# Expert weights split by GpSimd in the last attention groups, earlier weight loads, and new instruction orders

## The diff under test

On GpSimd a new item WP makes both parts of an expert's weights, the copy and then the subtraction. It stands for experts 0, 1 and 6, at the end of GpSimd's list for the last batch item. ScalarE has copies for experts 2, 3, 4, 5 and 7, and VectorE the subtractions for the same five; GpSimd's old item W, the subtractions of experts 4 and 5, is gone. The waits for the room of the high part move into a helper of their own, room_free, as they were. SyncE issues the loads of experts 1, 0, 6, 3 and 2 inside the last batch item's list, among the stacks of its last groups, and 5, 4 and 7 in CLOSING. All orders of all engines and the assignment of the PSUM banks are new as well, in OPENING and ORDER too (not shown).

```diff
@@ LAST
     "SP": [
-        "1SQ1 1SK0 1SQ0 1SQ3 1SK1 ~~RW3 1SQ2 ~~RW2 ~DR2 1SK2 1SK3 ~DR3 2SQ0 2SQ1 2SK0 2SK2 2SK1 DR0 2SK3 1MD 2SQ2 2SQ3 3SK0",
-        "3SQ0 3SQ1 3SQ2 2MD 3SK1 ~RW1 ~RW0 3SQ3 3SK2 3SK3 3MD",
+        "~~RW2 ~~RW3 1SK0 1SQ0 1SK2 1SQ1 1SK1 1SQ3 1SQ2 1SK3 2SQ0 ~DR3 ~DR2 2SQ1 2SK0 2SK3 2SK1 2SK2 2SQ3 1MD 2SQ2 W1 W0",
+        "~RW1 W6 3SQ0 3SK0 3SQ1 ~RW0 3SQ2 3SK1 2MD 3SK2 W3 3SK3 3SQ3 W2 DR0 3MD",
...
     "ACT": [
...
-        "~RT3 3MT 2E8 2E9 2E10 2E11 2E12 2E13 2E14 ~RS1 2E15 3E0 3E1 2NM 3E2 3E3 3E4 3E5 3E6 3E7 3E8 3E9 3E10 3E11 W0 3E12",
-        "3E13 3E14 3E15 W1 3NM W6 W3 W2 W4 NE0 W5 RT0 RT1 W7",
+        "3ME15 3LN0 2E9 3MT 2E10 2E11 2E12 2E13 2E14 2E15 3E0 3E1 3E2 3E3 ~RS1 2NM 3E4 3E5 3E6 3E7 W2 3E8 3E9 3E10 3E11 3E12",
+        "3E13 3E14 3E15 3NM W3 W5 W4 W7 RT0 NE0 RT1",
     "DVE": [
...
-        "~RC1 ~RG1 2NL ~LI1 PA W0 PC 3NL W1 W6 W2 OP0 OP1 LR0 LR1",
+        "~RC1 2NL ~LI1 ~RG1 PA PC 3NL W2 OP0 LR0 OP1 LR1",
     "POOL": [
-        "C3 ~~OP2 ~~OP3 LX0 LX1 LX2 LX3 ~~LR1 ~OP0 ~OP1 ~OP2 ~LR0 ~OP3",
+        "C3 ~~OP2 ~~OP3 LX0 ~~LR1 LX1 LX2 LX3 ~OP0 ~OP1 ~OP2 ~OP3 ~LR0 WP0 WP1 WP6",
@@ CLOSING
     "SP": [
-        "~DR2 W3 W0 ~~RW3 W1 W6 ~~RW2 ~DR1 ~DR3 W2 W4 W5 W7 EB ~RW0 ~RW1 ~RW3 ~RW2",
+        "W5 ~DR1 W4 ~~RW2 ~~RW3 ~DR3 ~DR2 W7 EB ~RW0 ~RW1 ~RW3 ~RW2",
     "DVE": [
-        "~OP2 ~OP3 W3 LO0 W7 LO1 LO2 ~RS0 ~RG0 FI0 LO3 LO4 FI1 ~LR2 ~LR3 FI2 FI3 LO5 ~RC0 LO6 FI4 LO7 FI5 FI6 LO8 ~LI0 ~RS1",
+        "W3 W7 ~OP2 LO0 W4 W5 ~OP3 LO1 ~RS0 ~LR2 ~LR3 LO2 FI0 LO3 FI1 FI2 LO4 ~RG0 FI3 LO5 ~RC0 LO6 FI4 FI5 LO7 ~RS1 LO8 FI6",
...
     "POOL": [
-        "~~LR1 ~OP0 ~OP1 GA0 GA2 GA3 GA5 ~OP2 GA4 ~OP3 GA1 W4 W5 ~LR0 GA6 SE0 GA7 GA9 SE1 SE3 GA8 SE2 SE4 GA10 ~LR1 GA12",
+        "~~LR1 ~OP0 ~OP1 GA5 GA0 ~OP2 GA4 GA3 ~OP3 GA1 GA2 ~LR0 ~LR1 GA6 GA7 SE0 GA8 SE3 SE1 GA9 SE2 SE4 GA10 GA11 SE5 GA12",
...
+        def room_free(eng, n):
+            if n in (0, 1):
+                wait(eng, s["q_mm"], NG * B)
+            elif n in (2, 3):
+                wait(eng, s["st_done"], 16 * (NG * B - 1))
+                if n == 3:
+                    eng.wait_ge(s["early_ready"], 1)
+            elif n in (4, 5):
+                wait(eng, s["st_done"], 16 * NG * B)
+            elif n == 6:
+                for h in range(HG):
+                    wait(eng, q_stacked[h], 48 * NG * B)
+                    wait(eng, k_stacked[h], 48 * NG * B)
+            else:
+                wait(eng, s["pv_done"], NT * NG * B)
...
                 elif kind == "W":
                     act.wait_ge(ew_in[n], 16)
-                    if n in (0, 1):
-                        wait(act, s["q_mm"], NG * B)
...
+                    room_free(act, n)
                     nc.scalar.activation(e_hi[:, n, :, :], e_lo[:, n, :, :].bitcast(F32), ACT.Copy).then_inc(ew_hi[n], 1)
...
-                elif kind == "W":
+                elif kind == "WP":
+                    pool.wait_ge(ew_in[n], 16)
+                    room_free(pool, n)
+                    nc.gpsimd.tensor_copy(e_hi[:, n, :, :], e_lo[:, n, :, :].bitcast(F32)).then_inc(ew_hi[n], 1)
                     pool.wait_ge(ew_hi[n], 1)
                     nc.gpsimd.tensor_tensor(e_lo[:, n, :, :], e_lo[:, n, :, :].bitcast(F32), e_hi[:, n, :, :].bitcast(F32),
                                             ALU.subtract).then_inc(s["ew_lo"], 1)
```

More of the change, by code:

```diff
@@ L34 @@
     "SP": [
-        "1SQ0 1SK0 1SK1 1SQ1 ~~RW2 ~~RW3 1SQ2 1SQ3 1SK2 1SK3 ^DC0 2SQ0 2SQ1 2SK0 2SQ3 2SK2 1MD 2SQ2 2SK1 2SK3 ^DC1 ~RW0 ^DC2",
-        "^DC3 ~RW1 3SK0 ~DR2 3SQ0 ~DR3 ^DX0 3SK1 ^DX1 2MD 3SQ1 ^DX2 3SQ2 ^DX3 3SK2 3SQ3 3SK3 DR0 3MD ^0SQ0 ^0SQ1 ^0SK0 ^0SK1",
+        "1SQ0 ~~RW2 1SK0 1SK1 1SQ1 ^DC0 ~~RW3 1SQ3 1SQ2 1SK2 ^DC1 1SK3 2SQ1 2SQ0 2SK0 2SK2 2SQ3 1MD 2SQ2 2SK1 2SK3 ~RW0 ^DC2",
+        "^DC3 3SK0 ~DR2 3SQ0 ~DR3 ^DX0 3SK1 3SQ1 ~RW1 2MD ^DX1 3SK2 ^DX2 3SQ2 ^DX3 3SQ3 3SK3 DR0 3MD ^0SQ1 ^0SQ0 ^0SK0 ^0SK1",
         "^0SQ2 ^0SK2 ^0SQ3 ^0SK3 ^0MD DR1",
@@ L39 @@
     "PE": [
[10 rows of a table removed]
[10 rows of a table added]
     ],
     "ACT": [
[8 rows of a table removed]
[8 rows of a table added]
     ],
     "DVE": [
[5 rows of a table removed]
[5 rows of a table added]
     ],
     "POOL": [
-        "C3 ~~OP2 ~~OP3 LX0 LX1 LX2 LX3 ~OP0 ~~LR1 ~OP1 ~LR0 ^C0 ^C1 ^C2",
+        "C3 ~~OP2 ~~OP3 LX0 LX1 LX2 ~~LR1 LX3 ~OP0 ~OP1 ~LR0 ^C0 ^C1 ^C2",
     ],
@@ L74 @@
     "SP": [
-        "^DC0 ^DC1 ^DC2 LW1 LC ^DC3 ^DX0 LW0 ^DX1 ^DX2 LW2 ^DX3 ^0SK1 ^0SK0 LW3 ^0SK3 ^0SK2 ^0SQ0 ^0SQ1 ^0SQ2 ^0SQ3 ^0MD",
+        "^DC0 ^DC1 ^DC2 LW1 LC ^DC3 ^DX0 LW0 ^DX2 ^DX1 LW2 ^DX3 ^0SK0 LW3 ^0SK2 ^0SK3 ^0SK1 ^0SQ0 ^0SQ1 ^0SQ2 ^0SQ3 ^0MD",
     ],
     "PE": [
[4 rows of a table removed]
[4 rows of a table added]
     ],
     "ACT": [
[4 rows of a table removed]
[4 rows of a table added]
     ],
     "DVE": [
[3 rows of a table removed]
[3 rows of a table added]
     ],
@@ L160 @@
 BANK_TABLE = [
-    "012310231031031031201203120103210320301301",
-    "3201321301203102310231023102031201230120310213023012012012012301201231301201202013213",
-    "21032021031031231201320132013213210021032023102310213201303210310310310321031032021023023020231031",
-    "03210203213213010320132013201301302230213231023120321302101320120120120132012013032031031030312012",
-    "01320301321321020130213021302102103310321312031230132103202130230230230213023021013012012010123023",
-    "02130102132132032012301230123023021102130103210312013021323012312312312301231230201203203202031231",
-    "23012023013013213203120312031231230023012021302103201230131203103103103120310312320321321323210310",
-    "31203231201201301321032103210310312231203230123021320312010321021021021032102103132130130131302102",
-    "10321310320320320321021302132132132121231012301230130123",
-    "012302012310230",
+    "012301230230230230120120120231010310310230",
+    "2310230213021320132013201320312032031231023120310321321321321032032033123023020230130",
+    "13023013021302132012301230123123120230123123102103210231030213013013013021321321100312132131321021",
+    "02132102130213023103210321032032031321302302310312031023121032132132132103203203311230320323203103",
+    "10320310321032102310231023102102103023102102130132013021323012312312312301201201133210120121201301",
+    "30120130123012302132013201320320321201203203210213021032131023123123123102302302211320230232302102",
+    "10230210231023103210321032103103102032103103120123012031232013213213213201301301122310130131301201",
+    "20130120132013203123012301230230231301230230213210321302101320120120120132032032211023203202031231",
+    "23102130210201230203210321032103133123120320132013013013",
+    "201302120310231",
 ]
@@ L177 @@
 STEPS = {f"{k}{p}": (k, i) for k in ("Q", "K", "V", "OP") for i, p in enumerate(("", "b", "c", "d"))}
-UNBOUND = {"W", "EB", "PA", "SA", "PC", "PB", "SB", "PD", "GA", "NE", "TO", "HI", "LO", "Y", "FI", "SE"}
+UNBOUND = {"W", "WP", "EB", "PA", "SA", "PC", "PB", "SB", "PD", "GA", "NE", "TO", "HI", "LO", "Y", "FI", "SE"}
 START = {"LW", "LC", "WT", "TH", "CS"}
@@ L751, in item @@
                     act.wait_ge(ew_in[n], 16)
-                    if n in (0, 1):
-                        wait(act, s["q_mm"], NG * B)
[L754 to L757, removed]
-                    elif n in (4, 5):
-                        wait(act, s["st_done"], 16 * NG * B)
-                    elif n == 6:
-                        for h in range(HG):
-                            wait(act, q_stacked[h], 48 * NG * B)
-                            wait(act, k_stacked[h], 48 * NG * B)
-                    else:
-                        wait(act, s["pv_done"], NT * NG * B)
+                    room_free(act, n)
                     nc.scalar.activation(e_hi[:, n, :, :], e_lo[:, n, :, :].bitcast(F32), ACT.Copy).then_inc(ew_hi[n], 1)
```

## What the kernel has to compute

```python
x = x + tanh(g_xattn) * xattn(layernorm(x), ctx, ctx)      # Q, K, V, 16-head softmax, Wo
xt = layernorm(x).reshape(4096, 512)
probs = softmax(xt @ router_w + router_b)
gate, idx = max(probs), argmax(probs)
out_all = einsum('th,ehd->ted', xt, expert_w) + expert_b    # expert_w: 8 x 512 x 512
e_out = take_along_axis(out_all, idx)
x = x + tanh(g_ffn) * gate[:, None] * e_out
```

## The kernel as it stood

| | before |
|---|---|
| time, median of 3 runs | 1059.48 us |
| the profiled execution's own time | 1056.26 us |
| its span in the profile | 1054.5 us |
| TensorE matmul, busy | 973.1 us (92%) |
| VectorE, busy | 746.6 us (71%) |
| ScalarE, busy | 811.2 us (77%) |
| GpSimd, busy | 262.9 us (25%) |
| mean granted TensorE clock | 0.982 |
| ScalarE copy of one expert to e_hi, 8 of them, median | 1.920 us |
| VectorE subtraction into e_lo, 6 of them: median, longest | 2.292 us, 11.460 us |
| VectorE maxima over 128x512, 512 of them, mean | 0.686 us |
| first and last issue of a load into e_lo | 858.4 and 874.0 us |
| first product of the expert layer | 908.2 us |

### Its profile

One profiled execution on the slowest core, in us unless ns is written; L12 is line 12 of the kernel. 1 busy time (PEld: TensorE's weight loads), 2 busy tenths in 40 slices (PEclk: granted clock), 3 DMA queues, 4 the chain that ended last, 5 costly groups with the idle time before them and its releaser, 6 DMA issues.

```text
span 1054.5 us, 18686 instructions
## 1 busy us (share of the span) xinstructions
PE 973.1 (92%) x5208; PEld 638.1 (61%) x5208; DVE 746.6 (71%) x1653; ACT 811.2 (77%) x1913; POOL 262.9 (25%) x318
## 2 busy tenths in 40 slices
PE   3898999999999999999989998999999996698996
PEld 2564467656765666566556655666566534577775
DVE  6745656876787578767876787678766787797654
ACT  4688988898889879988988899879988996233431
POOL 6003200420042004200420042004201006454663
PEclk9799999999999999999999999999999999799999
DMA  6334323432443245323532353245324249144542
GB/s 219 92 94 111 82 68 97 138 89 69 111 139 91 67 108 144 89 69 104 153 78 71 104 143 87 68 107 146 87 67 131 79 162 369 50 132 140 161 138 74
DMA packets 70884, 119.37 MB, mean 113 GB/s; under 512 B 17854, under 2 KB 18878, under 8 KB 70656
## 3 DMA queue, kind: packets, MB, share of 16 engines
q1 hardware_dynamic: 64544, 99.49, 33.9%
q0 software_dynamic: 6240, 18.68, 5.6%
HBM read 50.42 MB, written 18.66 MB: 66 GB/s over the span
## 4 chain that ended last, share of the span: by engine, by line
PE 68%; ACT 10%; issue 7%; DVE 6%; DMA 3%; SPq 3%; POOL 2%; DVEq 1%; ACTq 0%; POOLq 0%
PE jb L489 10%; PE jb L490 10%; PE jb L491 10%; PE jb L532 10%; PE hb L522 9%; PE sc L512 9%; PE sc L673 6%; ACT jb L707 5%; ACT probs L695 3%; SPq L452 2%; DVE e_lo L836 1%; PE hb L659 1%; DVE maxima L819 1%; PE jb L603 1%; DMA q_stack<-q_lo 1%
## 5 line engine op out<-in xcount | busy, mean ns | idle before, releaser
L819 DVE TENSOR_REDUCE maxima<-jb 128x1 f32<-128x512 f32 x512 | 336.0, 686 | 109.3 <-PE jb L532 106.7
L707 ACT ACTIVATE jb<-jb,maxima 128x512 f32<-128x512 f32 x512 | 341.9, 677 | 41.1 <-DVE maxima L819 37.6
L695 ACT ACTIVATE probs<-sc 128x512 f32<-128x512 f32 x512 | 284.2, 606 | 38.9 <-PE sc L512 28.7
L532 PE MATMUL jb<-k_stack,q_stack 96*128 96x512 f32 x512 | 207.6, 434 | 24.3 <-ACT jb L707 10.4
L512 PE MATMUL sc<-q_stack,k_stack 98*128 98x512 f32 x512 | 182.9, 420 | 3.1 <-ACT probs L695 1.7
L532 PEld LDWEIGHTS jb<-k_stack,q_stack 96*128 96x128 f32 x512 | 95.5, 190 | 109.7 <-ACT jb L707 59.5
L522 PE MATMUL hb<-probs,values 128*32 128x512 f32 x1024 | 136.5, 607 | 0.9 <-ACT probs L695 0.7
L512 PEld LDWEIGHTS sc<-q_stack,k_stack 98*128 98x128 f32 x512 | 93.3, 189 | 67.7 <-ACT probs L695 37.2
L707 ACT ACTIVATION_READ_ACCUMULATOR jb<-jb,maxima 128x1 f32 x512 | 112.9, 220 | 0.0
L1104 POOL TENSOR_TENSOR stage<-stage,gbo 128x512 f32<-128x512 f32 x31 | 40.8, 1318 | 254.7 <-DMA stage<-in_x 254.7
L1096 POOL TENSOR_TENSOR row<-rt,tiny 128x2 f32<-128x2 f32 x15 | 12.7, 846 | 257.5 <-DVE rt L901 257.5
(11 more groups left out here) (228 smaller groups left out, 1738.6 us busy)
## 6 DMA issues: line engine op xcount, KB each, us to landing
k_stack<-k_hi SPq DMA_DIRECT2D x256, 64.0 KB, 2.0
q_stack<-q_hi SPq DMA_DIRECT2D x256, 64.0 KB, 2.0
stage<-in_x SPq DMA_DIRECT2D x63, 256.0 KB, 3.0
stage<-in_ctx_t SPq DMA_DIRECT2D x32, 256.0 KB, 3.1
k_stack<-k_lo SPq DMA_DIRECT2D x128, 64.0 KB, 2.0
q_stack<-q_lo SPq DMA_DIRECT2D x128, 64.0 KB, 2.0
e_lo<-in_ew SPq DMA_DIRECT2D x8, 1024.0 KB, 11.7
rows<-row SPq DMA_DIRECT2D x30, 257.5 KB, 3.5
```

The source lines that it names most:

```text
L532: nc.tensor.matmul(jbs[j][:], q_stack[g % 2][0:MAXROW, n * P:(n + 1) * P], k_stack[g % 2][0:MAXROW, h * S:(h + 1) * S], start=True, stop=T ...
L695: nc.scalar.activation(probs[:, kt % 2, h, :], scs[(16 * g + n) % NSC][:], ACT.Exp)\
L707: nc.scalar.activation(jbs[j][:], jbs[j][:], ACT.Exp, bias=maxima[g % 2][:, n:n + 1], accum_out=row_sums[g % 2][:, n:n + 1]).then_inc(s["m ...
L819: nc.vector.tensor_reduce(maxima[g % 2][:, n:n + 1], jbs[j][:], AX.X, ALU.max, negate=True)\
```

## Expected

TensorE was taken to bound the attention, busy about 97% of each batch item. Savings of 9.2, 2.3, 2 and 1 us made 14.5, less perhaps 2 given back, orders zero: 1047 us, between 1040 and 1055.

## Measured

Change in run time: +1.3%.

The changed kernel takes 1074.11 us, the median of ten runs (1066.42 to 1078.67), and the kernel before 1058.45 us in its ten (1056.30 to 1062.42). The ratio is 1.0134, with a 95% interval of 1.0107 to 1.0161: the change makes the kernel slower, by some 14 us by the ratio and by 15.7 us between the medians. A ratio here is not the quotient of two medians, so the two can differ a little in the experiments too.

What follows compares the result with a forecast made beforehand.

Steps and rivals of the forecast that it cites:

- the new orders of the attention: Attention: with TensorE busy about 97% of each batch item, new instruction orders have little to win; counted as zero.
- The collision at the end: From 892 to 904 us, before the first expert product: VectorE and GpSimd subtractions stop blocking each other, 9.2 us saved.
- 14.5 us: Gap before the first expert product: total saving from blocking 9.2, one VectorE subtraction fewer 2.3, ScalarE copies 2, clock 1.
- strongest case for slower: Last groups: three 1 MB loads starve TensorE, GpSimd's 23 us delay routing and collide with VectorE, orders fit worse: 1065 us.
- GpSimd pays 23 us in time where it idles: GpSimd's casts and subtractions for three experts' weights: 7.7 us each, 23 us in all, in its idle time.
- the expert layer gives back perhaps 2 us: Expert layer after the attention: its own waits, for gathers and the plan, lose perhaps 2 us of the saving.
- The 2 us for two copies: ScalarE in the last groups: three copies fewer, two of them between the last exponentials, counted as 2 us saved.
- The clock term: Gap before the first expert product: TensorE's clock, 0.71 of full there, should fall less, saving 1 us.

## Afterwards

### Why the prediction was wrong

I forecast 1047 us, and the change takes 1074 us, slower by 1.34% instead of faster by 1.2%.

**The main cause: the new orders of the attention, which I took as worth nothing either way.** The prediction said that TensorE is busy 97% of each batch item, so that new orders have little to win, and it took zero for them. That step failed. With only the new orders and PSUM banks of the opening and of the first seven batch items in the kernel before, and the experts' weights made as before, it took 1080.6 us beside 1056.2, +24.5 us (ratio 1.0214, 1.0170 to 1.0259). With only these put back in the changed kernel it took 1061.6 us instead of 1074.1 (ratio 1.0046 instead of 1.0134). In the traces the six batch items from the end of item 0 to the end of item 6 take 626.9 to 630.3 us in every kernel with the old orders untouched, and 641.9 to 643.3 us in every one with the new ones. Of the 22.0 us that the changed kernel's trace is longer, 9.0 are lost up to the end of item 0 and 14.3 in these six items, all ahead of the first load of an expert's weights.

The reading behind the step was wrong in two ways. "Little to win" was taken for "little to lose", though an order can always be worse. And the 97% were not 97% of work: the six batch items keep TensorE's matmuls busy 612.4 us before and 624.6 us after, with 3405 matmuls and a clock of 1.00 in both, while the weight loads stay at 396.0 and 393.3 us. The Trainium skill says in Perfetto Trace Analysis, section Identifying the Most-Contended Engine, that the busy share of pipelined matmuls is no good measure of how close TensorE is to its roofline, and that MFU (the matmul work done, as a share of the peak) and the weight loads' share should be read instead; the trace agrees, with 12.2 us more of matmul busy time for the same matmuls, and with 63% of the stretch for weight loads where the matmul row shows 97%.

**How an order can cost so much.** TensorE, VectorE and ScalarE pass each tile of scores for the maxima on in turn, through four PSUM banks, and each works its list in order. In the six batch items with the new orders ScalarE waits 47.2 us for maxima instead of 26.9, and VectorE 86.0 us for scores instead of 72.8. How little it takes was shown in the kernel before: with nine of the 226 places of TensorE's list for a batch item changed, each so that two products for the maxima (M) stand side by side, the banks kept and nothing else changed, it took 1076.9 us beside 1056.2 (ratio 1.0170, 1.0120 to 1.0220), and 1.3 of the 2.5 us lost in each batch item come where such products stand closer among the output projection's steps. One of them waits 0.59 us there for ScalarE to free its bank, where before it followed a step of the projection without a wait. The Trainium skill (TensorE: Matmul & The Clock Gate, section The mechanism) says that matmuls start and end in program order, without reordering; the trace agrees, as the items behind the products that wait for their banks come late with them, 1.15 us by the end of that place.

That this same wait slows the changed kernel is not shown. Drawing the M apart at eight places of the changed kernel, with the old orders of the opening, left its six batch items at 643.3 us (1072.3 us in all, ratio 1.0161), and its weight loads wait less for the maxima's banks than those of the kernel before, 31.4 us against 41.1, where the nine moves raised this to 55.9. So which moves of the new orders cost, and whether the new banks have a part, stays open. An estimate from the starts of the matmuls in batch items 2 to 5 (with 0.23 us counted for each product of scores, 0.70 for each step of a projection, and 0.79 for each product with the values) puts about 1.6 of the 2.2 us that a batch item loses between the ninth product for the maxima of its group 2 and the tenth of group 3, the region in which 1.3 of the 2.5 us of the nine moves fell as well, and 0.5 where group 3 ends and the next item's first group begins. No run put back the order of one engine alone.

**The collision at the end: the mechanism was right, and its size partly luck.** The prediction said that the subtractions of VectorE and GpSimd block each other from 892 to 904 us, and that 14.5 us come back with 2 to be given back. The blocking is gone: the longest subtraction of VectorE takes 3.42 us in the changed kernel. The time from the last attention output to the first expert product falls from 34.0 to 19.8 us, 14.3 us less, which looks like the forecast. But the start of that stretch came late: counted from the last output of the item before, it is 115.4 us instead of 121.9, 6.5 us less. And with the split and its sooner loads alone, in the old orders, the stretch fell only by 7.7 us, to 26.3: TensorE then waited 3.22 and 4.44 us for two items of VectorE that belong to the attention's own output, each of which stands behind two subtractions in VectorE's list. The prediction had no such next wait in its sum. The Trainium skill (SBUF — State Buffer, section SBUF: two separate sides) calls the second port pair of VectorE an exclusive lock with GpSimd, taken by whichever starts first, for the whole instruction, if VectorE reads two inputs from SBUF and GpSimd reads SBUF too. The trace agrees on the blocking, with 11.46 us for an instruction that takes 2.29 alone, and with 0.68 to 0.69 us for the reductions from PSUM beside GpSimd's subtractions in the changed kernel, as ever. By the starts of the records it does not agree on who goes first: VectorE's record starts at 892.03 us, 0.34 us ahead of the first of GpSimd's two, and ends 2.2 us behind the second.

**What was wrong there is what it cost elsewhere.** With the split and its loads alone, in the orders of before, the kernel took 1057.7 us beside 1056.2 (ratio 1.0013, 0.9986 to 1.0040): what was gained was given back. The prediction named the way, three loads of 1 MB ahead of the last group's stacks (the transfers that bring TensorE its operands), as part of its strongest case for slower, but put nothing of it into the sum. With the loads sooner and nothing else, the kernel took 1061.1 us beside 1055.6 (ratio 1.0053, 1.0034 to 1.0071): TensorE waited 3.0 us for a transfer of q_stack and then ran with matmuls of 0.63 us, and the stretch from the last output of the item before to the second output of the last item took 60.7 us instead of 56.3. With the split it took 61.8. That is a term of some 5 us which the sum should have held.

"GpSimd pays 23 us in time where it idles" was also too easy. Its cost is 3 x (1.90 + 4.55) = 19.3 us, less than estimated, and mostly free. But VectorE does more than reduce from PSUM there. In the changed kernel a small subtraction of two SBUF tensors, on which the next group hangs, starts at 861.33 us while GpSimd subtracts; it takes 2.41 us instead of 0.18, and TensorE stands for 2.53 us (PE and PEld are TensorE, DVE is VectorE, POOL is GpSimd):

```profile
859.16 4.55 POOL L1113 TENSOR_TENSOR e_lo<-e_lo,e_hi 128x2048 fp32r<-128x2048 f32 x1
...
861.33 2.41 DVE L826 TENSOR_TENSOR maxima<-maxima,row_sums 128x16 f32<-128x16 f32 x1 [1.92 <-ACT row_sums L727]
...
863.80 0.38 PE L555 MATMUL jb<-ident,maxima 128*16 128x128 f32 x1 [2.53 <-DVE maxima L826]
```

**The smaller terms.** That the expert layer gives back perhaps 2 us was low: from its first product to the end it takes 151.4 us instead of 146.3, 5.1 us more, and 149.7 with the split alone. No run took this apart. The 2 us for two copies that stood between ScalarE's last exponentials rest on a misreading: before, one copy stood between them and one right behind, and in the changed kernel one (expert 2's) stands between them still. What is left of the term can't be seen, since the last groups take 95.7 us instead of 87.8. The clock term had the right sign in the place it was meant for (granted 0.91 instead of 0.83 between the last output and the first expert product), but the clock fell to 0.95 in the last groups, where it had been 1.00.

### What to carry to other kernels

When a diff changes instruction orders as well as the work, treat the orders as a change of their own with a cost of either sign: here the orders alone cost 24 us, and the moved work alone gained nothing. The same matmuls with a longer busy time at the same clock are waits in disguise; compare the weight loads and count the waits at the hand-over between engines. When a stall is taken away, look for the wait that ends next to last there: a stall of 12 us gave back 7.7. And ahead of moving a load sooner, ask which small transfers on a critical path will be issued behind it: 3 MB ahead of them cost 4.4 us in their stretch.

### What the runs showed of the hardware

A VectorE instruction as small as 128x16 with both inputs in SBUF waited out the rest of a GpSimd subtraction of 4.55 us: it took 2.41 us against a median of 0.176 us for its 32 instances, and ended 0.03 us behind GpSimd's. With the old orders put back in the changed kernel the same one took 1.65 us, again beside a subtraction of GpSimd and ending with it. The GpSimd subtraction itself is no slower when VectorE wants the same (4.50 us each where VectorE was blocked, 4.51 to 4.55 where it mostly was not).

A stall of TensorE can be paid twice. With the split alone it waited 2.64 us for a transfer, and the matmuls behind it took 0.63 us instead of 0.40; the window grew by 5.6 us, and its granted clock was 0.94 instead of 1.00.

The GpSimd cast grew less than in proportion: 0.619 us for 128x512 and 1.90 us for 128x2048, where four times the small one would have been 2.48.
